# A fused cross-attention layer: another order of work on every engine, and three small transfers moved from SyncE's queue to ScalarE's

**Profile.** One profiled execution on the slowest core, in us unless ns is written; L12 is line 12 of the kernel. 1 busy time (PEld: TensorE's weight loads), 2 busy tenths in 40 slices (PEclk: granted clock), 3 DMA queues, 4 the chain that ended last, 5 costly groups with the idle time before them and its releaser, 6 DMA issues.

```text
span 572.7 us, 10927 instructions
## 1 busy us (share of the span) xinstructions
PE 498.4 (87%) x3460; PEld 461.9 (81%) x3460; DVE 349.3 (61%) x739; ACT 295.9 (52%) x585; POOL 292.9 (51%) x253
## 2 busy tenths in 40 slices
PE   7899588799899897979897989899898989895847
PEld 5485576699899797979897989899897979895747
DVE  0364167759576775757484758576675767585451
ACT  0330276738374654747382838374564747372720
POOL 2342345947465563737363647465473737372611
PEclk9999799999989998999898999999898999898788
DMA  8964845345546464555545355546464555445232
GB/s 248 309 193 115 256 111 139 101 115 168 140 119 174 128 176 128 157 147 142 142 133 150 116 147 149 151 126 180 118 178 128 152 151 147 124 107 151 68 80 80
DMA packets 36611, 83.64 MB, mean 146 GB/s; under 512 B 4795, under 2 KB 20779, under 8 KB 36591
## 3 DMA queue, kind: packets, MB, share of 16 engines
q1 hardware_dynamic: 36591, 83.39, 53.0%
HBM read 30.68 MB, written 9.44 MB: 70 GB/s over the span
## 4 chain that ended last, share of the span: by engine, by line
PE 35%; SPq 26%; DMA 16%; issue 7%; DVE 6%; ACT 5%; POOL 4%; ACTq 0%; DVEq 0%; POOLq 0%
PE q_bank L489 14%; PE o_bank L601 8%; SPq L318 7%; DMA q_pack<-q_lo 7%; DMA q_pack<-rows 5%; SPq L343 4%; PE v_bank L547 4%; PE s_bank L535 4%; SPq L307 4%; SPq L320 3%; DVE r_pair L1104 3%; SPq L326 3%; DMA raw_q<-in_wq 2%; PE q_bank L508 2%; DMA o_all<-o_raw 2%
## 5 line engine op out<-in xcount | busy, mean ns | idle before, releaser
L812 POOL TENSOR_TENSOR p_lo<-p_raw,p_hi 128x512 fp32r<-128x512 f32 x128 | 164.7, 1288 | 210.0 <-ACT p_hi L925 209.9
L489 PE MATMUL q_bank<-x_hi,wq_hi 128*117 128x256 f32 (+1 forms) x400 | 120.4, 302 | 2.3 <-DVE wq_lo L1217 1.5
L924 ACT ACTIVATE p_raw<-s_bank 128x512 f32<-128x512 f32 x128 | 76.5, 598 | 72.9 <-PE s_bank L535 38.5
L489 PE MATMUL q_bank<-x_hi,wq_lo 128*117 128x256 f32 (+1 forms) x400 | 114.0, 293 | 0.0
L1090 DVE TENSOR_TENSOR o_raw<-v_bank,o_raw 36x512 f32<-36x512 f32 x128 | 86.1, 691 | 36.6 <-ACT o_raw L934 34.5
L1077 DVE TENSOR_REDUCE neg_max<-q_bank 128x3 f32<-128x360 f32 (+1 forms) x160 | 88.6, 554 | 29.3 <-PE q_bank L512 15.1
L601 PE MATMUL o_bank<-wo_hi,ot_hi 128*128 128x288 f32 x310 | 96.0, 310 | 8.2 <-POOL ot_lo L820 4.7
L489 PE MATMUL q_bank<-x_lo,wq_hi 128*117 128x256 f32 (+1 forms) x320 | 94.5, 295 | 0.0
L601 PE MATMUL o_bank<-wo_lo,ot_hi 128*128 128x288 f32 x310 | 91.1, 299 | 0.0
L535 PE MATMUL s_bank<-q_pack,k_pack 112*128 112x256 f32 x256 | 53.8, 306 | 40.6 <-DMA q_pack<-rows 20.3
L934 ACT COPY o_raw<-v_bank 46x512 f32<-46x512 f32 x128 | 73.7, 578 | 27.3 <-PE v_bank L547 25.3
(11 more groups left out here) (110 smaller groups left out, 888.9 us busy)
## 6 DMA issues: line engine op xcount, KB each, us to landing
q_pack<-q_hi SPq DMA_DIRECT2D x48, 360.0 KB
x_raw<-in_xt SPq DMA_DIRECT2D x16, 640.0 KB, 7.0
resid<-in_x SPq DMA_DIRECT2D x16, 576.0 KB, 4.1
q_pack<-q_lo SPq DMA_DIRECT2D x48, 180.0 KB
out<-resid SPq DMA_DIRECT2D x15, 576.0 KB, 6.3
o_all<-o_raw SPq DMA_DIRECT2D x64, 128.0 KB
o_all<-o_raw SPq DMA_DIRECT2D x48, 64.0 KB
raw_a<-in_wk SPq DMA_DIRECT2D x4, 288.0 KB, 5.4
```

Source lines behind the costliest of these rows:

```text
L489: mm = pe.matmul(bank[0:m, 0:TOK], w[0:k, kk, at:at + m], x[0:k, kk, :], start=(n == 0), stop=(n == len(terms) - 1))
L812: nc.gpsimd.tensor_tensor(p_lo[:, k % RING], p_raw[:, k % RING], p_hi[:, k % RING], ALU.subtract).then_inc(plo_rdy, 1)
L924: nc.scalar.activation(p_raw[:, k % RING], s_bank[k % 2][:], ACT.Exp, scale=SCALE)
```

**Starting point.**

- median of 3 runs: 579.28 us (577.94 to 581.57)
- the profiled execution's own time / span: 574.52 us / 572.7 us
- PE busy: 498.4 us (87%)
- DVE busy: 349.3 us (61%)
- ACT busy: 295.9 us (52%)
- POOL busy: 292.9 us (51%)
- mean granted TensorE clock: 0.949 of full speed
- DMA moved: 83.64 MB, mean 146 GB/s
- chain that ended last, by engine: PE 35%, SP's queue 26%, DMA 16%, issue 7%, DVE 6%, ACT 5%, POOL 4%

**Task.**

```python
# x (2, 2048, 576), ctx (2, 128, 576), 16 heads of 36 channels, float32
end_pos = seq - NUM_VIP                      # 128 - 136 = -8: 120 text keys, 8 vip keys
enc, vip = ctx[:, :end_pos, :], ctx[:, end_pos:, :]
lin = lambda x, W: jnp.einsum('bsd,ed->bse', x, W)
q = _heads(lin(x, Wq), HEADS)
k, v = _heads(lin(enc, Wk), HEADS), _heads(lin(enc, Wv), HEADS)
kv, vv = _heads(lin(vip, Wk_vip), HEADS), _heads(lin(vip, Wv_vip), HEADS)
out = _sdpa(q, k, v)          # softmax over the text keys
vip_out = _sdpa(q, kv, vv)    # softmax over the vip keys
return lin(merge(out), Wo) + lin(merge(vip_out), Wo_vip) + x
```

**Patch.** SP issues the residual load ahead of `pack_last`, all three parts of `pack` and `bring_max` right behind `bring_heads(0)`, and the other `bring_heads` and `bring_tails` behind them. `bring_sums` and `bring_vip` leave SP: ACT issues them on its own queue, one vip piece ahead of `keep(7)`, the sums and the other vip piece behind it. PE, DVE, ACT and POOL run the same instructions in another order within the unit; `turn_max` stands two half-outputs earlier relative to `last_output`. The PSUM banks of some `guide` and `queries` products alternate differently, with the waits that go with it. The last unit on PE is as before.

```diff
--- before.py
+++ after.py
@@ -233,8 +233,8 @@
         kvip_bank = [v_flat[1], s_flat[0]]
         value_bank = [o_bank[0][:], o_bank[1][:], s_flat[0], s_flat[1]]
 
-        QUERY_AT = {True: (0, 1, 0, 1, 0), False: (0, 1, 0, 0, 0)}
-        GUIDE_AT = {True: (1, 0) * 5, False: (1, 1, 0, 1, 1, 0, 1, 0, 1, 0)}
+        QUERY_AT = {True: (0, 1, 0, 1, 0), False: (0, 1, 0, 1, 0)}
+        GUIDE_AT = {True: (1, 0) * 5, False: (1, 0, 0, 1) + (1, 0) * 3}
         sel_bank = {False: [o_bank[0][:], o_bank[1][:], o_bank[0][:]], True: [q_bank[0][:], q_bank[1][:], s_flat[0]]}
         out_bank = {(t, False): [o_bank[0], o_bank[1]] for t in range(BLK)}
         out_bank |= {(0, True): [o_bank[0], o_bank[1]], (1, True): [v_flat[0], v_flat[1]]}
@@ -327,13 +327,6 @@
                 sp.wait_ge(nmlo_rdy, u + 1)
                 sp.dma_start(words(q_pack[MAXROW + 2:MAXROW + 4, b, :, :]), words(nm_lo)).then_inc(max_in[b], 16)
 
-            def bring_sums(j, b):
-
-                u = BATCHES * j + b
-                sp.wait_ge(kept, PAIRS * (u + 1))
-                reach(sp, recip_rdy, u)
-                sp.dma_start(r_sum, o_raw[SUM_AT:SUM_AT + 2, :, :]).then_inc(sums_in, 16)
-
             def bring_heads(j, b, c):
 
                 u = BATCHES * j + b
@@ -346,14 +339,6 @@
 
                 reach(sp, tail_rdy, BATCHES * j + b)
                 sp.dma_start(o_all[0:REST, FULL, :], o_raw[32:HD, :, :]).then_inc(repacked, 16)
-
-            def bring_vip(j, b):
-
-                reach(sp, otlo_rdy[2], BATCHES * j + b)
-                for half in range(2):
-                    place = half ^ b
-                    sp.dma_start(o_all[place * VROWS:(place + 1) * VROWS, KC, :],
-                                 o_raw[SUM_AT + 2:KEPT, half * PAIRS:(half + 1) * PAIRS, :]).then_inc(repacked, 16)
 
             def load_residual(j, b):
                 u = BATCHES * j + b
@@ -375,22 +360,18 @@
                 if not last:
                     sp.wait_ge(xlo_rdy, XPARTS * (u + 2))
                     load_x(j + 1, b)
+                if has_last(j, b):
+                    load_residual(*last_unit(j, b))
                 if more:
                     pack_last(nj, nb)
-                if has_last(j, b):
-                    load_residual(*last_unit(j, b))
                 bring_heads(j, b, 0)
                 if more:
-                    pack(nj, nb, 0)
+                    for a in range(PARTS):
+                        pack(nj, nb, a)
+                    bring_max(nj, nb)
                 bring_heads(j, b, 1)
-                if more:
-                    pack(nj, nb, 1)
-                    pack(nj, nb, 2)
-                    bring_max(nj, nb)
                 bring_heads(j, b, 2)
-                bring_sums(j, b)
                 bring_heads(j, b, 3)
-                bring_vip(j, b)
                 bring_tails(j, b)
                 if has_last(j, b):
                     store(*last_unit(j, b))
@@ -473,10 +454,8 @@
                     pe.wait_ge(qlo_rdy, c - 1)
                 elif c == 2:
                     pe.wait_ge(qlo_rdy, CHUNKS * u + 1)
-                elif c == 3:
-                    pe.wait_ge(qlo_rdy, CHUNKS * u + 3)
                 else:
-                    pe.wait_ge(guide_max, JOBS * u + 3)
+                    pe.wait_ge(guide_max, JOBS * u + {3: 1, 4: 3}[c])
                 m, at, bank = SIZES[c], STARTS[c], q_bank[QUERY_AT[first][c]]
                 terms = []
                 for kk in range(FULL):
@@ -498,10 +477,10 @@
                 if first and i < 2:
 
                     pe.wait_ge(qlo_rdy, 4 + i)
-                elif not first and i in (0, 2, 5):
-                    pe.wait_ge(qlo_rdy, CHUNKS * u + {0: 2, 2: 4, 5: 5}[i])
-                elif not first and i in (1, 3, 4):
-                    pe.wait_ge(guide_max, JOBS * u + {1: 1, 3: 2, 4: 4}[i])
+                elif not first and i in (0, 1, 3, 5):
+                    pe.wait_ge(qlo_rdy, CHUNKS * u + {0: 2, 1: 3, 3: 4, 5: 5}[i])
+                elif not first and i in (2, 4):
+                    pe.wait_ge(guide_max, JOBS * u + i)
                 else:
                     pe.wait_ge(guide_max, JOBS * u + i - 1)
                 bank = q_bank[GUIDE_AT[first][i]]
@@ -671,40 +650,40 @@
                 if not before:
                     pe.wait_ge(kdiag1_rdy, PARTS)
                 guide(nj, nb, 0)
+                values(j, b, 1)
+                last_spread(0)
+                last_spread(1)
                 scores(j, b, 3)
-                last_spread(0)
+                guide(nj, nb, 1)
                 queries(nj, nb, 3)
-                guide(nj, nb, 1)
-                values(j, b, 1)
-                last_spread(1)
+                guide(nj, nb, 2)
                 values(j, b, 2)
-                guide(nj, nb, 2)
+                last_spread(2)
+                scores(j, b, 4)
                 guide(nj, nb, 3)
-                scores(j, b, 4)
-                last_spread(2)
                 scores(j, b, 5)
                 queries(nj, nb, 4)
+                scores(j, b, 6)
                 guide(nj, nb, 4)
-                scores(j, b, 6)
                 values(j, b, 3)
+                guide(nj, nb, 5)
+                values(j, b, 4)
+                guide(nj, nb, 6)
                 last_output(0, 0)
-                guide(nj, nb, 5)
-                guide(nj, nb, 6)
-                values(j, b, 4)
+                guide(nj, nb, 7)
+                scores(j, b, 7)
                 last_output(0, 1)
-                scores(j, b, 7)
-                guide(nj, nb, 7)
+                guide(nj, nb, 8)
+                values(j, b, 5)
                 last_output(1, 0)
-                values(j, b, 5)
-                guide(nj, nb, 8)
+                guide(nj, nb, 9)
                 last_output(1, 1)
+                turn_max(nj, nb)
+                last_output(2, 0)
                 values(j, b, 6)
-                guide(nj, nb, 9)
-                last_output(2, 0)
-                turn_max(nj, nb)
                 last_output(2, 1)
+                values(j, b, 7)
                 last_output(3, 0)
-                values(j, b, 7)
                 last_output(3, 1)
 
             def text_keys(c, kk):
@@ -864,23 +843,29 @@
                     if second(j, b):
                         split_wo(c)
 
+                def next_split(part):
+                    if not last:
+                        split_x(j + 1, b, part)
+
                 low_probs(j, b, 0)
                 second_weights(0)
                 low_probs(j, b, 1)
                 second_weights(1)
                 low_probs(j, b, 2)
                 second_weights(2)
-                last_low(0)
                 low_probs(j, b, 3)
                 second_weights(3)
+                last_low(0)
                 last_low(1)
+                low_probs(j, b, 4)
                 last_low(2)
                 second_weights(4)
-                for k in range(4, PAIRS):
-                    low_probs(j, b, k)
-                if not last:
-                    for part in range(XPARTS):
-                        split_x(j + 1, b, part)
+                next_split(0)
+                low_probs(j, b, 5)
+                low_probs(j, b, 6)
+                next_split(1)
+                next_split(2)
+                low_probs(j, b, 7)
 
             def step(j, last):
                 for b in range(BATCHES):
@@ -933,6 +918,22 @@
                     reach(act, sums_in, 16 * u)
                 nc.scalar.copy(o_raw[:, 2 * k:2 * k + 2, :], v_bank[k % 2][0:KEPT]).then_inc(kept, 1)
 
+            def bring_sums(j, b):
+
+                u = BATCHES * j + b
+                act.wait_ge(kept, PAIRS * (u + 1))
+                reach(act, recip_rdy, u)
+                act.dma_start(r_sum, o_raw[SUM_AT:SUM_AT + 2, :, :]).then_inc(sums_in, 16)
+
+            def bring_vip(j, b, half):
+
+                u = BATCHES * j + b
+                act.wait_ge(kept, PAIRS * u + (half + 1) * PAIRS // 2)
+                reach(act, otlo_rdy[2], u)
+                place = half ^ b
+                act.dma_start(o_all[place * VROWS:(place + 1) * VROWS, KC, :],
+                             o_raw[SUM_AT + 2:KEPT, half * PAIRS:(half + 1) * PAIRS, :]).then_inc(repacked, 16)
+
             def split_inverse(j, b):
 
                 u = BATCHES * j + b
@@ -987,41 +988,44 @@
                 next_queries(0)
                 exponentials(j, b, 0)
                 second_weights(0)
-                next_queries(1)
                 exponentials(j, b, 1)
                 second_weights(1)
+                next_queries(1)
                 if before:
                     split_inverse(*last_unit(j, b))
                 next_queries(2)
                 exponentials(j, b, 2)
                 second_weights(2)
                 keep(j, b, 0)
-                last_high(0)
-                next_queries(3)
                 exponentials(j, b, 3)
                 second_weights(3)
                 keep(j, b, 1)
```

(38 more changed lines are left out.)

**Estimate beforehand.** The prediction took a steady unit to be bounded by TensorE plus one wait, before the first scores, for packed queries and maxima. Its terms summed as 579.3 - 30 - 6 + 14 = 557 us, range 542 to 575.

**Effect.** The kernel now needs 4.2% less time.

The changed kernel takes 554.48 us (median of 4 runs, 551.24 to 558.88) against 578.61 us (4 runs, 576.67 to 581.57): a ratio of 0.9584, 95% interval 0.9505 to 0.9662. Its profiled execution took 554.62 us with a span of 552.8 us, 19.9 us less than the span before.

What follows compares the result with a forecast made beforehand.

Steps and rivals of the forecast that it cites:

- the first scores' wait is the bound: On PE, waiting for packed queries and maxima: some 2.6 us per unit should mostly go, 30 us at best.
- the maxima come some 1.5 to 2.5 us earlier: In SP's queue: reordered transfers and an earlier turn on PE let the maxima be issued 1.5 to 2.5 us earlier.
- the earlier turn of the maxima on PE helps: On PE: the turn, a half-output and a value product earlier, helps issue the maxima 1.5 to 2.5 us earlier.
- The clock: PE's granted clock, 0.96 in the steady part: with fewer gaps part of the 4% returns, perhaps 6 us.
- The 14 us taken back: Later sums and reciprocal may hold PE's spreads, and ScalarE spends about 2 us a unit issuing: 14 us for both.
- the prediction's way to 586 us: ScalarE's issues held up by packs, late exponentials stall PE: 3 us a unit lost; slower by over 1%: chance 0.09.

**Why the prediction was right in its time and wrong in half of its steps.**

**The cause of the gain** is one transfer's place in SP's order. A head transfer stood between the first and the second pack of the queries; the next unit's first scores wait for the packs and for the maxima that SP issues behind them. With only this transfer moved behind the maxima, and nothing else changed, the kernel before took 546.69 us, ratio 0.9451 (0.9387 to 0.9515), at least all of the gain of the whole change (554.48 us, 0.9584). SP's new order and the moved sums, with the old compute order, took 551.83 us; the new compute order with the old transfers 576.73 us, ratio 1.0013.

Inside a unit the single move did this, in medians over the 12 middle units. The burst of six pack issues took 7.99 us instead of 9.02 us. The head transfer's own issue had taken 2.43 us in the unit read, against 0.60 us for the first head transfer of a unit, but a pack in its place takes 2.2 to 3.3 us too, so that only about 1 us was to be saved there. The maxima had become ready just as SP ended the packs, and the first of their two issues took 2.2 us straight behind them; with SP free for about 1 us before, it took 0.7 us. The second was thus issued 23.2 us into the unit instead of 25.7 us, and the packs' data had drained at 26.6 us instead of 28.1 us. The unit took 28.39 us instead of 30.56 us; some 0.8 us of that is the clock, since half of the middle units had begun at the lower level before (31.33 us against 29.80 us for the others), and none did with the one move.

**That the first scores' wait is the bound, and that the maxima come some 1.5 to 2.5 us earlier**: right. The second maxima transfer is issued 23.5 us into a middle unit instead of 25.7 us, and PE's wait at the first scores fell from 38.7 to 20.1 us. The prediction gave 30 us to this term; it brought 18.6 us, since its 2 us a unit took the change in issue time for a change in waiting: PE itself now also arrives later.

**That the earlier turn of the maxima on PE helps**: true but smaller than its size on PE, and of no use without SP. The turn stands one half-output and one value product earlier, as the prediction has it (relative to the half-outputs alone it is one and not two). Moved later by 1.7 us of PE work in the changed kernel it cost 0.6 us a unit (562.36 us). With the old SP order, where the packs are issued only 23.1 us into the unit, the whole new compute order gave nothing. Two things must both be ready, the maxima and SP; before, they came level.

**The clock**: the direction was right, the size too small. Before, 6 of 12 middle units ran with a part at the lower level, each with 1.4 us or more of added PE busy time (28.42 against 26.98 us); after, none did. PE's busy time fell by 12.1 us (498.4 to 486.3 us), not by the 6 us that the prediction gave to the clock. The clock is not a gain by itself, though: the new compute order alone had every middle unit at 1.00 and was no faster.

**The 14 us taken back**, because the sums start later and may hold the spreads on PE, and because ScalarE now spends time on issues: the sum needed such a term, but the named causes did not show. With sums and vip pieces back on SP the time was 556.19 us against 554.48 us, within the intervals, and the unit was 29.22 against 29.23 us. The first spreads never waited for the reciprocal in the steady part. ScalarE's three issues take 1.9 us a unit, in time in which it would be waiting for the next queries. Each took 0.61 to 0.80 us in the middle units, so the prediction's way to 586 us, by issues held up as SP's were, did not come about either. What was in fact given back is PE's wait for `q_lo` before `guide`: 21.6 us over the run after, 1.54 us in the unit read. The new order puts one more DVE operation, of 0.69 us, ahead of the low part of the last query chunk, and the operation ahead of that, which subtracts for the tails of the last output, takes 1.28 us where it took 0.42 us, as it now starts earlier within a POOL operation and both times ends 0.28 us after it. The low part is then made 1.5 us after its high part is ready. This delays the packs too, to 14.0 us of the unit, where an undisturbed unit of before has them at 13.2 us.

So the forecast of 557 us met 554.48 us with terms of 30, 6 and 14 us where the traces show 18.6 us less at the first scores, 12.1 us less PE busy time and 10.8 us more idle time elsewhere on PE: 18.6 + 12.1 - 10.8 = 19.9 us, the difference of the spans (572.7 and 552.8 us). That the result lay near the middle of the range does not confirm the terms.

**What stays open**: what sets the 5 to 6 us from the issue of the second maxima transfer to its landing. In all eight profiles the first scores of the middle units start about 0.1 us after the last semaphore update of the maxima; the last one of the packs comes 1.2 to 2.2 us before them (medians). The landing follows the draining of the packs more closely than its own issue: the unit ends 1.7 to 2.5 us after the packs' last packet in every kernel, but 4.9 to 7.1 us after the second maxima issue. That would make the whole burst, and not only the maxima's place behind it, what the next unit waits for; no run separates the two. With the maxima on ScalarE's queue they were issued 1.1 us earlier and landed no earlier (7.04 against 5.56 us after the issue, 562.17 us in all), so waiting in SP's queue is not the reason, or not alone. The Trainium skill, DMA: Bandwidth & Descriptors, section "Issuing engines are not separate DMA queues", says that transfers started by different engines run on the same 16 DMA engines and interleave, and that only the sequencer's issue time is saved. Both queue runs agree: 556.19 us against 554.48 us for sums and vip pieces on one queue or the other, and no earlier landing for the maxima. Nor is it shown that the single move beats the whole change, as the two were timed on different chips and their intervals overlap a little (0.9387 to 0.9515 and 0.9505 to 0.9662); the units of the traces, 28.39 and 29.23 us, point that way.

**What to carry to other kernels.**

A small transfer in a burst of large ones from one queue lengthens the burst and moves its end up to what is issued next, which then issues slowly: here about 1 us of burst, and 2.2 us for the first maxima issue instead of 0.7 us. Put into the burst only what the next wait needs, and move anything with slack behind it, before reordering the compute engines. When an order on many engines changes, run the queue's part and the compute part apart: here one line had the whole gain, and the rest of the change brought nothing on top of it.

**What the runs showed of the hardware.**

- An issue's time on SP depends on what was issued just before it. Two transfers of the maxima took 1.89 and 1.55 us to issue straight behind the packs, and 0.71 and 0.66 us when SP had been idle for 1.6 us. In the units shown the third issue of the burst takes 2.43 to 2.82 us, whether it is a head transfer (2.43 us) or a pack (2.46 and 2.82 us). The Trainium skill, Perfetto Trace Analysis, section "DMA Instruction — HWDGE (DVE, Sync)", has the profiled time of such an issue contain the generation of its descriptors and not the movement of the data, and says that more descriptors can be generated than fit in the descriptor buffer. The doubled and nearly tripled issue times behind the packs would fit a buffer that is full; no run here shows its filling.
- The gap before the first scores does not by itself decide PE's clock. With the new compute order alone the units had gaps of 1.8 to 2.2 us and all stayed at 1.00, while about half of those of the kernel before, behind gaps of 1.9 to 3.3 us, fell to 0.91 to 0.95; with the new transfers alone and gaps of 0.2 to 1.8 us, one middle unit still showed 0.94.
- A DVE operation took three times as long where it started early in a POOL operation and not at its end. The subtraction in `low_tails` (64 x 256) took 0.42 us in the middle units of before and 1.26 to 1.28 us in those of after. In all 32 executions in these two kernels it ended 0.28 to 0.30 us after the end of the POOL operation that ran when it started. No run moves one of the two alone.
